# A transformer block with experts: new places for all steps, a reordered setup, and the second normalisation's rows on ScalarE

### What is the reference?

```python
mod = (silu(c) @ wmod).reshape(8, 6, 1, 256)
sa, ca, ga, sb, cb, gb = (mod[:, k] for k in range(6))
ga, gb = (sign(g) * max(abs(g), 0.25) for g in (ga, gb))
h = layernorm(x) * (1 + ca) + sa
x = x + ga * attention(h, wq, bq, wk, bk, wv, bv, wo, bo)
h = layernorm(x) * (1 + cb) + sb
p = softmax(h @ router_w.T); gate = top 4 of p, 0 elsewhere
shared = sum over 2 of gelu(h @ up_s.T) @ down_s.T
routed = sum over 16 of (gelu(h @ up_r.T) * gate) @ down_r.T
x = x + gb * (shared + routed)
```

### What was edited?

All tables of places have new numbers. "late" leaves HEAD and gets a place between the first score operands; the image after FIRST starts more or fewer items ahead (LEAD). The setup's steps change engines and order: the identity spread over four rows goes from VectorE to ScalarE, the silu steps of VectorE stand ahead of the row choices, the constants of the second pair of score operands and of the values move into one GpSimd item "fill" with a place, the biases by row are made by TensorE right behind the first transposes, the second weight split moves into "late", and the first score operands wait for the low part of the input only where they read it. The second normalisation's rows are made by ScalarE as x times rstd plus (-mean times rstd), the latter made by GpSimd.

```diff
-HEAD = [("x_pre", 0, 1), ("h1T", 0, 0), ("h1T", 1, 0), ("late", 0, 0), ("first", 0, 0), ("first", 1, 0), ("first", 2, 0), ("first", 3, 0)]
-EARLY = {("first", 4): 3.35, ("first", 5): 5.32, ("first", 6): 9.51, ("first", 7): 11.99, ("qk", 2): 11.62, ...
+HEAD = [("x_pre", 0, 1), ("h1T", 0, 0), ("h1T", 1, 0), ("first", 0, 0), ("first", 1, 0), ("first", 2, 0), ("first", 3, 0)]
+EARLY = {("late", 0): 4.47, ("fill", 0): 14.82, ("first", 4): 3.2, ("first", 5): 5.04, ("first", 6): 9.23, ("first",
...
-LEAD = {"light": (12, 0, 6), "full": (2, 0, 0), "first": (8, 6, 12)}
+LEAD = {"light": (12, 0, 6), "full": (2, 0, 0), "first": (10, 4, 6)}
...
 # BESIDE, MOVED, MOST, SECOND, THIRD, LAST, LIGHTLY, AFTER, OPENING: new numbers throughout
...
 GpSimd
             power(0, mv[0], rstd[0], s_ln1, s_rs1)
-            pool.memset(q_aug[1][:].bitcast(U32), 0).then_inc(s_aug1, 1)
-            pool.memset(k_aug[1][:].bitcast(U32), 0x3C003C00).then_inc(s_aug1, 1)
...
+                if kind == "fill":
+                    pool.memset(q_aug[1][:].bitcast(U32), 0).then_inc(s_aug1, 1)
+                    pool.memset(k_aug[1][:].bitcast(U32), 0x3C003C00).then_inc(s_aug1, 1)
+                    for m in v_aug:
+                        pool.memset(m[:], 1.0).then_inc(s_aug1, 1)
...
                 elif kind == "stats2":
-                    power(b, mv[1], rstd[1], s_ln2, s_rs2)
+                    wait(pool, s_ln2, 12, b, 8)
+                    mean, var = mv[1][:, :, 0], mv[1][:, :, 1]
+                    pool.tensor_scalar(rstd[1][:], var, EPS, None, ALU.add).then_inc(s_rs2, 1)
+                    wait(pool, s_rs2, 4, b, 1)
+                    pool.tensor_scalar(var, mean, -1.0, None, ALU.mult).then_inc(s_rs2, 1)
+                    pool.tensor_tensor(rstd[1][:], rstd[1][:], minus_half[:], ALU.pow).then_inc(s_rs2, 1)
+                    wait(pool, s_rs2, 4, b, 3)
+                    pool.tensor_tensor(var, var, rstd[1][:], ALU.mult).then_inc(s_rs2, 1)
...
 ScalarE
+            scalar.wait_ge(s_const, 6)
+            scalar.activation(four_times(ident_wide), ident[:].rearrange("p (h d) -> p h d", d=DH).unsqueeze(2).broadcast_to([P, 8, 4, DH]),
+                              ACT.Copy).then_inc(s_rep, 1)
...
+                elif kind == "rows2":
+                    wait(scalar, s_rs2, 4, b, 4)
+                    for t in range(TT):
+                        scalar.activation(rows[:, t, :], x_post2[b % 2][:, t, :], ACT.Identity, bias=mv[1][:, t, 1:2],
+                                          scale=rstd[1][:, t:t + 1]).then_inc(s_ln2, 1)
...
 VectorE
+            dve.wait_ge(s_silu, 1)
+            dve.tensor_scalar(silu_t, silu_t, 1.0, None, ALU.add).then_inc(s_silu, 1)
...
             dve.wait_ge(s_const, 6)
-            dve.tensor_copy(four_times(ident_wide), ident[:].rearrange("p (h d) -> p h d", d=DH).unsqueeze(2).broadcast_to([P, 8, 4, DH])
-                            ).then_inc(s_rep, 1)
...
-            for m in range(2):
+            def w4_lo(m):
...
+            w4_lo(0)
...
                 if kind == "late":
+                    w4_lo(1)
...
-                    for n in range(2):
-                        for kc in range(TT):
-                            dve.memset(v_aug[n][:, kc, :], 1.0).then_inc(s_aug1, 1)
...
-                elif kind == "rows2":
-                    ln_rows(rows, x_post, mv[1], rstd[1], s_ln2, s_rs2, b)
...
 TensorE
                 if kind == "late":
-                    pe.wait_ge(s_rep, 1)
-                    pe.wait_ge(s_small, 64)
-                    for pair in range(4):
-                        ins = pe.matmul(DB[1][:, 2 * pair:2 * pair + 2], ident_wide[:, P * pair:P * (pair + 1)], bqk[:, 0:4:2], start=True, stop=True)
-                    ins.then_inc(s_pickT, 1)
+                    pe.wait_ge(s_small, 48)
...
+                    if item == ("h1T", 1, 0):
+                        pe.wait_ge(s_rep, 1)
+                        pe.wait_ge(s_bqk, 16)
+                        for pair in range(4):
+                            ins = pe.matmul(DB[1][:, 2 * pair:2 * pair + 2], ident_wide[:, P * pair:P * (pair + 1)], bqk[:, 0:4:2], start=True, stop=True)
+                        ins.then_inc(s_pickT, 1)
...
                 elif kind == "first":
-                        pe.wait_ge(s_h1lo, 2)
+                        pe.wait_ge(taken["h1T"], 2)
...
+                    terms = [(part, 0, c) for part in range(2) for c in range(DC)] + [(0, 1, c) for c in range(DC)]
+                    for k, (part, low, c) in enumerate(terms):
+                        if n == 0 and low and c == 0:
+                            pe.wait_ge(s_h1lo, 2)
```

More of the change, by code:

```diff
@@ L58 @@
 FIRST, LIGHT = -1, 6
-BESIDE = {("stats1", 0): (-5, 14.04), ("rows1", 0): (-5, 18.48), ("x_pre", 0): (-6, 22.95), ("h1T", 0): (-4, 2.15),
[4 rows of a table removed]
[L64 to L78, removed]
[7 rows of a table removed]
-    (24, 3.39), ("oT", 3, 7): (32, 6.03), ("gateT", 0, 7): (34, 6.39), ("einv", 0, 0): (6, 0.15), ("gates", 0, 0): (6,
-    1.9), ("qk_out", 3, 7): (25, 17.42), ("qk", 2, 7): (25, 18.26), ("qk_in", 0, 7): (25, 2.41), ("qk_out", 2, 0):
[5 rows of a table removed]
[L93 to L100, removed]
[4 rows of a table removed]
[L105 to L109, removed]
@@ L115 @@
-SPLITS = [(0, 3), (0, 7), (0, 11), (2, 11), (3, 9)]
-LEAD = {"light": (12, 0, 6), "full": (2, 0, 0), "first": (8, 6, 12)}
-MOST = {"max": [0.32, 0.65, 3.42, 5.98, 7.42, 8.23, 12.51, 13.14], "exp": [0.72, 3.47, 5.81, 7.1, 9.55, 13.0, 13.8,
-    15.73], "down": [0, 2.79, 6.26, 9.87, 13.06], "up": [16.68, 17.34, 18.49, 19.57, 29.9], "gated": [16.17, 19.89,
-    22.01, 22.6, 27.23], "hi": [17.39, 23.59, 24.93, 29.04, 29.84], "turn": [17.05], "early": [22.64, 26.67, 26.83,
-    26.96, 28.36, 28.39, 28.39, 28.97], "pv": [22.48, 28.87, 28.87, 29.9], "ahead": [24.49, 25.43, 25.66, 27.37,
-    28.33, 29.9, 29.9, 29.9], "oraw": [29.9]}
@@ L122 @@
-SECOND = {"max": [2.09, 3.9, 5.22, 7.37, 9.06, 11.24, 12.82, 13.56], "exp": [0, 3.46, 5.22, 7.23, 9.34, 11.29, 12.87,
-    15.24], "down": [0, 4.08, 7.43, 10.95, 12.97], "up": [17.03, 17.86, 22.64, 24.69, 29.9], "gated": [17.37, 20.17,
-    22.87, 23.65, 29.48], "hi": [19.69, 25.89, 27.99, 28.18, 29.8], "turn": [17.17], "early": [15.04, 18.8, 19.32,
-    21.0, 25.24, 25.39, 28.32, 29.9], "pv": [13.31, 27.3, 29.13, 29.9], "ahead": [21.78, 23.7, 24.08, 24.62, 27.06,
-    28.14, 29.34, 29.88], "oraw": [29.9]}
@@ L127 @@
-THIRD = {"max": [0.97, 2.42, 4.65, 7, 9, 10.72, 13, 17.03], "exp": [0, 3.1, 4.63, 7.28, 8.64, 10.33, 12.8, 13.48],
-    "down": [0.73, 4.44, 7.42, 10.89, 14.47], "up": [17.05, 17.72, 17.91, 18.77, 20.58], "gated": [10.96, 11.03,
-    19.14, 21.46, 26.35], "hi": [19.53, 23.7, 24.47, 24.82, 25.34], "turn": [18.11], "early": [18.55, 19.47, 22.25,
-    23.73, 23.9, 27.16, 27.58, 29.27], "pv": [24.75, 27.39, 28.71, 29.9], "ahead": [23.07, 24.49, 28.79, 28.8, 29.05,
-    29.9, 29.9, 29.9], "oraw": [29.9]}
@@ L132 @@
-LAST = {"max": [0, 0, 2.82, 5.76, 8.69, 10.15, 11.68, 14.81], "exp": [0, 4.02, 6.19, 7.18, 8.81, 11.54, 13.3, 14.45],
-    "down": [0.07, 4.79, 7.45, 10.55, 13.42], "up": [17.94, 18.66, 20.01, 23.5, 23.86], "gated": [18.57, 22.62, 23.01,
-    23.83, 29.9], "hi": [19.39, 20.09, 23.75, 25.88, 28.32], "turn": [18.62], "early": [3.14, 3.43, 3.43, 3.43, 3.43,
-    3.43, 3.73, 6.35], "pv": [27.17, 28.58, 28.64, 29.3], "ahead": [24.5, 25.6, 25.83, 28.38, 28.65, 29.39, 29.66,
-    29.9], "oraw": [29.9]}
@@ L137 @@
-LIGHTLY = {"max": [0.21, 4.43, 6.94, 8.16, 9.89, 10.98, 12.98, 16.09], "exp": [2.43, 6.87, 6.93, 10.71, 11.03, 15.35,
-    15.53, 18.13], "down": [5.92, 16.23, 20.07, 22.1, 27.3], "up": [0, 0, 4.8, 5.4, 11.34], "gated": [6.43, 7.44,
-    17.78, 20.93, 24.17], "hi": [22.3, 24.1, 24.62, 29.61, 29.69], "turn": [24.35], "early": [21.07, 26.22, 29.43,
-    29.54, 29.9, 29.9, 29.9, 29.9], "pv": [15.6, 21.1, 24.41, 29.08], "ahead": [15.1, 22.68, 24.4, 24.43, 25.03,
-    26.88, 27.08, 28.67], "oraw": [29.36]}
@@ L142 @@
-AFTER = {"max": [0, 0, 0, 0, 6.46, 6.95, 10.67, 18.38], "exp": [0, 0.39, 0.39, 0.39, 0.56, 0.77, 2.35, 3.85], "down":
-    [1.44, 8.44, 11.69, 17.88, 20.57], "up": [1.16, 2.97, 6.83, 15.66, 19.46], "gated": [6.13, 11.36, 13.81, 19.34,
-    25.51], "hi": [11.91, 14.18, 21.59, 24.96, 26.4], "turn": [25.08], "early": [16.37, 27.54, 28.58, 29.19, 29.19,
-    29.32, 29.9, 29.9], "pv": [4.79, 4.85, 11.03, 22.23], "ahead": [10.9, 14.69, 17.13, 17.38, 20.84, 20.84, 21.45,
-    25.77], "oraw": [10.47]}
@@ L147 @@
-OPENING = {"max": [0.19, 0.36, 3.65, 5.27, 5.85, 7.22, 9.78, 10.31], "exp": [4.14, 11.77, 16.24, 18.67, 18.83, 22.19,
-    26.42, 28.11], "down": [2.29, 6.8, 10.99, 14.94, 20.03], "up": [24.53, 25.56, 27.44, 27.44, 27.78], "gated": [0,
-    0, 0, 2.85, 12.72], "hi": [17.36, 22.83, 25.12, 28.25, 29.9], "turn": [26.7], "early": [14.92, 17.49, 18.59,
-    22.96, 24.39, 26.61, 27.21, 29.9], "pv": [29.9, 29.9, 29.9, 29.9], "ahead": [26.9, 27.34, 28.16, 28.57, 29.48,
```

(116 more changed lines are left out.)

### What did one profiled run look like?

One profiled execution on the slowest core, in us unless ns is written; L12 is line 12 of the kernel. 1 busy time (PEld: TensorE's weight loads), 2 busy tenths in 40 slices (PEclk: granted clock), 3 DMA queues, 4 the chain that ended last, 5 costly groups with the idle time before them and its releaser, 6 DMA issues.

```text
span 909.0 us, 19413 instructions
## 1 busy us (share of the span) xinstructions
PE 846.5 (93%) x7652; PEld 450.6 (50%) x7652; DVE 645.1 (71%) x1252; ACT 665.0 (73%) x1125; POOL 396.6 (44%) x331
## 2 busy tenths in 40 slices
PE   4878887999999999999999999999999999998998
PEld 4322133365445555565545555566555554555455
DVE  7856577677688878777788777876787778544332
ACT  3488777878788788878788787788886777854342
POOL 5373224234544453444635453444535253347353
PEclk9988889999999999999999999999999999999999
DMA  7043500531217102450217102450233300420140
GB/s 252 2 115 104 140 1 30 175 66 48 76 54 206 52 1 89 129 145 26 83 53 206 48 19 82 147 141 13 70 113 105 111 2 3 151 94 1 64 154 25
DMA packets 47290, 77.18 MB, mean 85 GB/s; under 512 B 6392, under 2 KB 41432, under 8 KB 43104
## 3 DMA queue, kind: packets, MB, share of 16 engines
q1 hardware_dynamic: 47200, 75.94, 27.3%
HBM read 63.47 MB, written 12.34 MB: 83 GB/s over the span
## 4 chain that ended last, share of the span: by engine, by line
PE 65%; DVE 18%; ACT 9%; issue 4%; POOL 4%; ACTq 0%; DVEq 0%; POOLq 0%
PE scalar_bank L945 18%; PE down_bank L1106 17%; DVE neg_max L902 7%; PE vector_bank L1025 6%; PE vector_bank L1008 6%; PE scalar_bank L1008 6%; PE vector_bank L945 5%; DVE rows L758 3%; ACT q_aug L692 3%; DVE gelu L889 2%; PE scalar_bank L1037 2%; POOL act_lo L650 2%; PE vector_bank L1043 2%; ACT gelu L741 2%; DVE o_raw L893 1%
## 5 line engine op out<-in xcount | busy, mean ns | idle before, releaser
L902 DVE TENSOR_REDUCE neg_max<-vector_bank 128x1 f16<-128x512 f32 x484 | 305.8, 684 | 51.3 <-PE vector_bank L1008 44.6
L706 ACT ACTIVATE probs<-scalar_bank 128x512 f32<-128x512 f32 x486 | 260.5, 603 | 48.8 <-PE scalar_bank L1008 44.5
L650 POOL TENSOR_TENSOR act_lo<-gelu,act_hi 128x512 f16<-128x512 f32 x144 | 180.7, 1275 | 136.4 <-ACT act_hi L683 123.1
L1106 PE MATMUL down_bank<-down_hi,act_hi 64*128 64x256 f16 x1120 | 179.1, 270 | 1.9 <-DVE rows L877 1.5
L1106 PE MATMUL down_bank<-down_hi,act_lo 64*128 64x256 f16 x1120 | 178.2, 269 | 0.0
L1106 PE MATMUL down_bank<-down_lo,act_hi 64*128 64x256 f16 x1120 | 178.2, 269 | 0.0
L889 DVE TENSOR_TENSOR gelu<-gelu,gates 128x512 f32<-128x512 f32 x128 | 116.7, 928 | 65.8 <-ACT gelu L741 65.2
L1008 PE MATMUL vector_bank<-k_aug,q_aug 64*128 64x512 f16 x484 | 133.6, 392 | 11.1 <-DVE neg_max L902 6.0
L1008 PE MATMUL scalar_bank<-q_aug,k_aug 64*128 64x512 f16 x486 | 134.2, 387 | 5.2 <-ACT f_ring L669 2.4
L741 ACT ACTIVATE gelu<-scalar_bank 128x512 f32<-128x512 f32 x144 | 84.7, 596 | 70.5 <-PE scalar_bank L945 39.4
L1025 PE MATMUL vector_bank<-probs,v_aug 128*32 128x512 f32 x992 | 118.5, 601 | 0.0
(11 more groups left out here) (193 smaller groups left out, 1259.6 us busy)
## 6 DMA issues: line engine op xcount, KB each, us to landing
gates<-gates_by_expert SPq DMA_DIRECT2D x32, 1024.0 KB, 4.9
q_aug<-q_parts SPq DMA_DIRECT2D x90, 64.0 KB, 3.4
k_aug<-k_parts SPq DMA_DIRECT2D x90, 64.0 KB, 4.1
x_pre<-in_x SPq DMA_DIRECT2D x8, 512.0 KB, 5.9
x_post<-in_x SPq DMA_DIRECT2D x8, 512.0 KB, 5.4
out<-x_post SPq DMA_DIRECT2D x16, 256.0 KB, 2.5
gates<-in_w_up SPq DMA_DIRECT2D x4, 576.0 KB, 10.6
gates<-in_w_down SPq DMA_DIRECT2D x4, 576.0 KB, 3.9
```

What stands on the lines that cost most here:

```text
L650: pool.tensor_tensor(act[1][:, c, :], gelu[:, n % NGELU, :], act[0][:, c, :], ALU.subtract).then_inc(s_elo, 1)
L706: scalar.activation(probs[:, n % U, :], src[:], ACT.Exp, scale=SCALE).then_inc(taken[kind], 1)
L902: dve.tensor_reduce(neg_max[:, (u // 2) % TT, at:at + 1], src[:], AX.X, ALU.max, negate=True).then_inc(done, 1)
L1106: ins = pe.matmul(o, act[a][at:at + 64, act_slot(b, c), tok:tok + P], wd[w][at:at + 64, c, :], start=n == 0 and k == 0, stop=c == NEX - 1 ...
```

### How fast was the old version?

| what | before |
|---|---|
| time, median of 3 | 910.02 us |
| profiled execution, its own time | 910.85 us |
| span of the profiled execution | 909.0 us |
| TensorE (PE) busy | 846.5 us, 93% |
| ScalarE (ACT) busy | 665.0 us, 73% |
| VectorE (DVE) busy | 645.1 us, 71% |
| GpSimd (POOL) busy | 396.6 us, 44% |
| granted TensorE clock, mean | 0.984 |
| DMA | 77.18 MB, 85 GB/s |

### What was predicted before the run?

The prediction took TensorE to bound the kernel from 200 us on and a chain of single waits the opening. From 910.0 us it subtracted 7 (opening), 1 (full stage) and 0.5, giving about 901.5 us, range 891 to 911.

### Faster or slower?

New time over old: 0.9759, so faster.

| what | before | after |
|---|---|---|
| median | 910.31 us (4 runs) | 888.25 us (4 runs, 887.85 to 889.05) |
| ratio | | 0.9759, 95% interval 0.9742 to 0.9776 |
| span of the profiled execution | 909.0 us | 886.1 us |
| TensorE busy | 846.5 us | 834.1 us |
| first up product of the first image, start in the trace | 176.2 us | 177.5 us |

The last three rows are worked out from the starts of the first `up_lo` product of each image. The run divides at these starts: the opening and the light groups ended 1.3 us later than before, the seven steps from one image to the next took 646.7 us instead of 667.3, and the end 61.8 instead of 65.5.

What follows compares the result with a forecast made beforehand.

Steps and rivals of the forecast that it cites:

- the opening: Start of the kernel, a chain of single waits: setup change starts transposes up to 7 us sooner; 7 us saved, not 14.
- the stage that was put at 1 us: From 200 us on, where TensorE carries the time: new places and rows moved to ScalarE save 1 us.
- new places can win only from idle time of TensorE: From 200 us on: TensorE busy 98.25 us of 100, so at most idle time, some 10 us in 600, can be won.
- VectorE is not what ends there: From 200 us on: freeing VectorE of four second-normalisation steps of 1241 ns per image does not shorten the stage.
- still has to run: Opening: remaining modulations, 3.42 and 3.51 us of TensorE, move later but must run; hence 7 us saved, not 14.
- The stage from 60 to 200 us: TensorE neither full nor at full clock, 31.47 us busy of 40 at 0.83; new places act either way, 0 to 1 us saved.
- The tail: Last stage: keeps its halved steps, final multiplications and stores, so nothing saved.
- The way to the slower side: After the opening TensorE is thinner, another 100 us at 0.83 clock: up to 17 us lost, about 919 us; slower 0.14.

### Why was the prediction right on the side and wrong in the size?

The prediction was 901.5 us with a range of 891 to 911, and faster at 0.76. The time is 888.25 us against 910.31: faster, and below the range. The side is right by luck as far as its reasons go: 7 of the 8.5 us forecast stood in the opening, which gave nothing, and the stage that was put at 1 us gave nearly all.

**The step that failed: "new places can win only from idle time of TensorE".** The prediction read a TensorE that is busy for 98.25 us of 100 at full clock from 200 us on, took the idle 2% as all that a new order could win, and put the stage at 1 us. It was worth some 20 us: in the traces, the seven steps from one image's first up product to the next took 646.7 us instead of 667.3. An image at full load went from 100.9 to 97.4 us, 1.5 us of it idle time and 2.0 us busy time, for the same products. Busy time is not fixed work here: the down products and the scores use 64 of the 128 rows, and two of them overlap for most of the time. 144 down products of one kind kept a mean of 270 ns each while the time that they covered fell from 24.0 to 23.0 us. That the places alone shorten the busy time was shown on the chip: with the new places of the full stage and nothing else new, an image had 97.68 us of busy TensorE instead of 99.15, at full clock. That closer pairing is the reason is read from the traces, and no run isolated it.

**The step that failed beside it: "VectorE is not what ends there", so the moved rows are worth nothing.** VectorE is at 80% and in the old order ends only waits of 1.1 us per image for the gates and 0.2 us for a row maximum. In the new order it ends a longer one. With new places and the rows still on VectorE, TensorE waited 2.4 us per image for row maxima that stood behind 3.9 us of row steps, an image took 100.1 us or more, and the kernel with nothing but the new places of the full stage took 925.4 us, 14.6 us of it from the old table of the tail; the changed kernel with only its rows put back took 906.5 us. With the rows moved and the old places the kernel took 930.5 us, 20 us more than before: ScalarE's exponentials then stood behind them, and TensorE waited 2.1 us more per image. In both kernels some images also had a granted clock of 0.98 instead of 1.00, so these losses are not all waiting. Only both together give 97.4 us per image. **The main cause of the 22 us is this pair: the denser order of the full stage and the rows on ScalarE that let it run without a wait.** A kernel with just this pair and the matching table for the tail took 890.2 us, 20.7 of the 22 us.

**The opening, 7 us forecast, came to nothing.** Its mechanism was half right. The row steps of the first image took 1.39 us instead of 4.59, as said, and the first product for the maxima began at 23.9 us instead of 31.9. But moving the identity's spread off VectorE, which the forecast counted at 4.2 us, let the row steps begin only 0.3 us sooner: two other memsets of GpSimd, which the change left where they were, had stood beside the spread and now stood beside VectorE's first small step, which took 3.1 us, while the same spread took 0.61 us on ScalarE. And the lead of 8 us was gone by the 17th of these products (43.3 us against 43.5): the modulations with their loads and VectorE's steps behind them now stand between the first operands, and the moved memsets stand at 48 us ahead of the second image's rows, which TensorE waited 6.0 us for. The first up product starts at 177.5 us, 1.3 us later than before. A kernel with the old setup and opening and all else new was within 2 us of the changed one. With these memsets moved to an idle stretch of GpSimd the kernel took 886.5 us, 1.8 us less, with intervals that touch. Work moved off a chain has to land where its engine is idle; the prediction counted what left the chain and only said of the rest that it "still has to run".

**The stage from 60 to 200 us, 0 to 1 us forecast:** no gain, as the late first up product shows. More of it ran at half clock: from 60 to 200 us the granted clock was 0.87, against 0.90 before.

**The tail, nothing forecast, gave 3.6 us.** The prediction argued that its code stays the same; two waits of TensorE, 1.9 us for gelu and 1.5 us for the last multiplication before the accumulators are free, went with the new table. All four kernels with that table ended in 61.8 us, the kernels with the old one in 64.6 to 65.5.

**The way to the slower side,** 17 us for another 100 us at 0.83 clock, did not come about: at full load the granted clock stayed 1.00, and only the 0.87 instead of 0.90 from 60 to 200 us lies in its direction.

### What carries over to other kernels?

A busy share near 100% bounds what can be won only if each instruction takes the array alone. Where products use half of it, compare the mean time from one start to the next with that of an unbroken row of them before calling the engine full: here 62.2 ns for a down product in the old order against some 55 in a row of twelve.

Judge an order and an assignment to engines together. Here the rows alone lost 20 us, the places alone gained nothing at full load, and both together gained 20 us; a slack engine in the old order need not be slack in the new one. Tables of places found together, the tail's too, can't be mixed either: one old table cost 15 us (905.2 us with it, 890.2 with the new one).
